# Graph attention with a mixture-of-experts tail: groups of two graphs instead of four, one PSUM bank per dense stage

**Profile.** The page is one execution under the profiler, slowest core; times in us unless marked ns, Lnnn a source line. Parts: engine busy times, 40 slices in busy tenths (PEclk is TensorE's granted clock), DMA queues, the critical chain, the costliest instruction groups (busy, mean ns, idle before and its releaser), DMA issues.

```text
span 2969.8 us, 45704 instructions
## 1 busy us (share of the span) xinstructions
PE 2391.3 (81%) x15374; PEld 1771.6 (60%) x15374; DVE 1678.6 (57%) x3630; ACT 1015.4 (34%) x1975; POOL 1889.1 (64%) x1899
## 2 busy tenths in 40 slices
PE   5637989999999999635796979787887979797967
PEld 2316777777777777523564656565565656565644
DVE  3552333333333333166777787777777777878733
ACT  2441111111111111031453635454544454453625
POOL 3217777777777777457675767676766666676702
PEclk9657999999999999858898989899998989898979
DMA  7544444444444444367545454555454555546400
GB/s 177 169 133 118 131 130 131 130 131 130 131 130 130 131 131 130 106 210 213 151 140 165 125 167 138 153 145 167 138 159 139 149 146 148 156 132 178 115 14 8
DMA packets 188540, 410.45 MB, mean 138 GB/s; under 512 B 32343, under 2 KB 103989, under 8 KB 187945
## 3 DMA queue, kind: packets, MB, share of 16 engines
q0 software_dynamic: 107328, 321.62, 37.6%
q1 hardware_dynamic: 79606, 79.37, 8.9%
q10 hardware_dynamic: 1442, 7.33, 1.0%
HBM read 370.16 MB, written 38.00 MB: 137 GB/s over the span
## 4 chain that ended last, share of the span: by engine, by line
PE 32%; DVE 9%; issue 7%; POOL 4%; ACT 2%; DMA 1%; DVEq 0%; ACTq 0%; POOLq 0%
PE banks L1843 22%; PE banks L1827 9%; POOL kv_rows L1549 3%; DVE kv_rows L1658 2%; DVE x_tile L1797 1%; DVE prod L1681 1%; POOL parts L1568 1%; DVE score_raw L1686 1%; PE banks L1815 1%; DMA kv_rows<-kv_table,kv_stage 1%; ACT parts L1636 1%; ACT wide L1635 1%; PE banks L1865 1%; ACT actT L1603 1%; DVE actT L1701 0%
## 5 line engine op out<-in xcount | busy, mean ns | idle before, releaser
L1549 POOL DMA_INDIRECT kv_rows<-kv_table,kv_stage x800 | 827.6, 1035 | 313.8 <-issue 209.7
L766 POOL DMA_INDIRECT rows<-hn_table,src_stage x800 | 758.1, 948 | 276.6 <-issue 240.9
L894 PE MATMUL banks<-w_parts,agg 128*125 128x384 f16 x4320 | 758.6, 333 | 0.0
L894 PEld LDWEIGHTS banks<-w_parts,agg 128*125 128x125 f16 x4320 | 588.0, 140 | 111.6
L1827 PE MATMUL banks<-kv_rows,hot_node 128*125 128x264 f32 x1600 | 447.1, 428 | 128.4 <-DVE kv_rows L1658 100.7
L823 DVE TENSOR_TENSOR agg<-banks,agg 128x450 f16<-128x450 f32 x200 | 125.2, 626 | 576.2 <-ACT agg L783 576.2
L1827 PEld LDWEIGHTS banks<-kv_rows,hot_node 128*125 128x125 f32 x1600 | 320.8, 208 | 212.8 <-issue 141.5
L1568 POOL TENSOR_TENSOR parts<-wide,parts 128x500 f16<-128x500 f32 x200 | 242.9, 1225 | 301.0 <-ACT parts L1636 300.3
L783 ACT ACTIVATE agg<-banks 128x450 f16<-128x450 f32 x200 | 111.7, 559 | 722.2 <-PE banks L880 722.2
L1635 ACT ACTIVATE wide<-banks,bn_bias,bn_scale 128x500 f32<-128x500 f32 x320 | 244.9, 765 | 233.5 <-PE banks L1843 229.2
L880 PE MATMUL banks<-hot,rows 128*128 128x108 f16 (+2 forms) x3200 | 214.8, 222 | 130.2 <-DMA rows<-hn_table,src_stage 130.2
(11 more groups left out here) (217 smaller groups left out, 2126.1 us busy)
## 6 DMA issues: line engine op xcount, KB each, us to landing
rows<-hn_table,src_stage POOLq DMA_INDIRECT x800, 4.0
kv_rows<-kv_table,kv_stage POOLq DMA_INDIRECT x800, 3.8
kv_table<-kvo SPq DMA_DIRECT2D x40, 250.0 KB
hot_nodeT<-turned_one_hots SPq DMA_DIRECT2D x80, 125.0 KB
relation_weights<-res SPq DMA_DIRECT2D x12, 576.0 KB
weights_back<-relation_weights SPq DMA_DIRECT2D x9, 768.0 KB, 9.6
x_in<-in_x POOLq DMA_DIRECT2D x10, 500.0 KB, 14.6
hn_table<-hl SPq DMA_DIRECT2D x10, 500.0 KB
```

Source lines behind the costliest of these rows:

```text
L766: p.indirect_dma_start(out=rows[b % RING][:, k, :], out_offset=None, in_=t["tab"], in_offset=bass.IndirectOffsetOnAxis(ap=stage[q][:, col: ...
L894: m = e.matmul(cps[g % 2][h][0:GN, 0:HC], agg[g % 2][:, pa, kc, r, :], w[:, r, kc, pw, h * HC:(h + 1) * HC], start=(first == 0), stop=(fir ...
L1549: p.indirect_dma_start(out=kv[b % RK][:, k, :], out_offset=None, in_=t["kv"], in_offset=bass.IndirectOffsetOnAxis(ap=stage[h][:, col:col + ...
```

**Old kernel.**

| what | value |
|---|---|
| median time of three runs | 2976.37 us (2973.31 to 2980.37) |
| profiled execution: time, span | 2971.82 us, 2969.8 us |
| granted TensorE clock, mean | 0.902 of full speed |
| busy: TensorE, VectorE, ScalarE, GpSimd | 2391.3, 1678.6, 1015.4, 1889.1 us |
| first and last start of the edge product (L1681) in `attend` | 1297.3 and 2826.8 us |
| start of the last store of rows | 2960.0 us |

**Task.**

```python
def _L0_gnn_ref(h, src, dst, etype, ...):
    hn = graph_norm(h, gn1_w, gn1_b, gn1_ms)
    Q = rel_graph_conv(hn, ...)      # K and V likewise: 9 relations, a sum over the edges of each node
    score = jnp.sum(K[src] * Q[dst], axis=-1, keepdims=True)
    score = jnp.exp(jnp.clip(score / sqrt(dh), -10.0, 10.0))
    wV = segment_sum(score * V[src], dst)
    z = segment_sum(score, dst)
    attn = (wV / (z + 1e-06)).reshape(N, D)
    h1 = attn @ O_w + O_b
    h2 = graph_norm(h1, gn2_w, gn2_b, gn2_ms)
    return jax.nn.relu(h2 @ ffn1_w + ffn1_b) @ ffn2_w + ffn2_b

def _L0_ffn_ref(x, ...):             # 8 experts of three layers
    w = softmax(x @ Wr + br)
    h = relu(bn1(einsum('bfd,edh->bfeh', x, W1) + b1))
    h = relu(bn2(einsum('bfeh,ehk->bfek', h, W2) + b2))
    y = einsum('bfeh,ehd->bfed', h, Wo) + bo
    return einsum('bfed,fe->bfd', y, w)

x = x + _L0_gnn_ref(layernorm(x), ...)
x = x + _L0_ffn_ref(layernorm(x), ...)
```

**Change tried.** A group is now two graphs (250 nodes, ten blocks, 20 half blocks). A dense result fits one bank: one for the front (projection to up), one for the row steps, one for each layer of the experts. The dense steps of one group are spread over the edges of the three groups that follow, by a table for each engine; the semaphores that count steps are split into three chains for each engine. The experts' sum starts from `x_tile` into a buffer of its own (`x_sum`), the sync engine loads the next rows once expert 0's sum has read the last ones, and its loads of graphs and rows and its stores come in a new order. Activations and matmuls that had 500 nodes now have 250, and there are twice as many of them.

```diff
-TG = 4
+TG = 2
...
-CHAIN = [f"l{n + 1}_{t - n}" for t in range(NX + 2) for n in range(3) if 0 <= t - n < NX]
-WHEN = {"attnT": 4, "o": 6, "up_0": 9, "up_1": 10, "down": 13, "rowsT": 16, "route": 18, "l1_0": 18, "l1_1": 19, "mixT": 20,
-        "l2_0": 21, "l1_2": 22, "l2_1": 23, "l3_0": 24, "bo_0": 24}
-for _n, _x in enumerate(CHAIN[6:]):
-    WHEN[_x] = 25 + _n * 14 // 18
-    if _n == 1:
-        WHEN["bo_1"] = WHEN[_x]
...
+HALVES = 2 * BS
+LAYERS = {f"l{n + 1}_{e}": 33 + 2 * e + 3 * n for e in range(NX) for n in range(3)}
+PE_AT = {"attnT": 4, "o": 7, "up_0": 17, "up_1": 19, "down": 23, "rowsT": 28, "route": 32, "mixT": 36, "bo": 40, **LAYERS}
+ACT_AT = {"attnT": 5, "o": 8, "gn_std": 11, "gn_hi": 14, "up_0": 18, "up_1": 20, "ln_std": 26, "rowsT": 29, "mix_exp": 34,
+          "mixT": 37, **{x: n + 1 for x, n in LAYERS.items() if x[:2] != "l3"}}
+DVE_AT = {"attnT": 6, "g_stats": 9, "g_sums": 10, "g_scale": 12, "g_out": 13, "g_low": 15, "x1": 24, "r_stats": 25, "r_out": 27,
+          "rowsT": 30, "logit": 33, "mix": 35, "mixT": 38, "bo": 41,
+          **{x: n + 2 for x, n in LAYERS.items() if x[:2] == "l2"}, **{x: n + 1 for x, n in LAYERS.items() if x[:2] == "l3"}}
+POOL_AT = {"up_0": 19, "up_1": 21, **{x: n + 2 for x, n in LAYERS.items() if x[:2] == "l1"}}
+in_order = lambda at: sorted(at, key=lambda x: at[x])
+FRONT = ("attnT", "o", "up_0", "up_1", "gn_std", "gn_hi", "g_stats", "g_sums", "g_scale", "g_out", "g_low")
+PE_OF = {x: [x] for x in in_order(PE_AT)}
...
-        xt = sb("x_tile", [GN, TG, D], F32)
+        xa = sb("x_tile", [GN, TG, D], F32)
+        xb = sb("x_sum", [GN, TG, D], F32)
         actT = sb("actT", [128, 2, KC, TT], F16)
-        gnT = sb("gnT", [128, 2, KC, TT], F16)
-        wide = sb("wide", [128, 4, TT], F32)
-        rows = wide[0:GN].rearrange("p a b -> p (a b)")[:, 0:TG * D].rearrange("p (g d) -> p g d", g=TG)
+        rowT = sb("rowT", [128, 2, KC, TT], F16)
+        wide = sb("wide", [128, 2, KC, TT], F32)
+        rows = sb("rows_normed", [GN, TG, D], F32)
+        wideb = sb("wide_experts", [128, 4, KC, TT], F32)
+        upper = sb("up_parts", [128, 2, 2, KC, TT], F16)
...
+        three = lambda n: {k: sem(f"{n}_{k}_steps") for k in ("front", "rows", "experts")}
+        PE, AC, DV, PO = (Chains(three(n), of) for n, of in (("tensor", PE_OF), ("scalar", ACT_OF), ("vector", DVE_OF),
+                                                             ("pool", POOL_OF)))
...
-        pair = [t["psum"][:, 4:6, :], t["psum"][:, 6:8, :], t["psum"][:, 0:1, :]]
-
-        PAIR = {"attnT": 0, "o": 1, "up_0": 0, "up_1": 1, "down": 0, "rowsT": 1, "route": 1, "mixT": 2, "bo_0": 2, "bo_1": 2}
...
+        BANK = {"front": ps[7], "rows": ps[0], "l1": ps[4], "l2": ps[5], "l3": ps[6]}
+        bank_of = lambda p: BANK["front" if p in FRONT else p[:2] if p[:2] in BANK else "rows"]
+        turned = lambda bk: bk[:, 0:KC * TT].rearrange("p (k t) -> p k t", k=KC)
...
+            def body(edges, *groups):
+                for slot in range(HALVES):
+                    if edges is not None:
+                        edges_step(edges, slot // 2, slot % 2)
+                    for age in (2, 1, 0):
+                        for p in in_order(at):
+                            if at[p] == slot + HALVES * age and groups[age] is not None:
+                                product(groups[age], p)
 
             if general:
                 with eng.Fori(0, NS) as i:
-                    schedule(i, None, product, late)
+                    for p in in_order(at):
+                        product(i, p)
                 return
-            schedule(None, lambda b, h: edges_step(0, b, h), None, late)
-            with eng.Fori(0, NS - 2) as i:
-                schedule(i, lambda b, h: edges_step(i + 1, b, h), product, late)
-            schedule(NS - 2, lambda b, h: edges_step(NS - 1, b, h), product, late)
+            body(0, None, None, None)
+            body(1, 0, None, None)
+            body(2, 1, 0, None)
+            with eng.Fori(0, NS - 4) as i:
+                body(i + 3, i + 2, i + 1, i)
+            body(NS - 1, NS - 2, NS - 3, NS - 4)
             for b in range(2):
                 for half in range(2):
                     edges_step(NS, b, half)
-            schedule(NS - 1, None, product, late)
+            body(None, NS - 1, NS - 2, NS - 3)
+            body(None, None, NS - 1, NS - 2)
+            body(None, None, None, NS - 1)
...
+                def load_rows(s):
+                    earlier(sp, s, DV, "l3_0_add")
+                    sp.sem_inc(ticks)
+                    sp.dma_start(xa[:], a["x"][bass.ds(s * TT, TT), :].rearrange("(g p) d -> p g d", p=GN)).then_inc(x_loaded, 16)
+                def store_rows(s):
+                    sp.wait_ge(*DV.at(s, f"l3_{NX - 1}_add"))
+                    sp.sem_inc(ticks)
+                    sp.dma_start(out[bass.ds(s * TT, TT), :].rearrange("(g p) d -> p g d", p=GN), xb[:]).then_inc(stored, 16)
...
-                    for k in range(TG + 2):
-                        load_graph(0, k)
-                    with sp.Fori(0, NS - 2) as s:
-                        ffn_rows(s, range(2, TG + 2))
-                    ffn_rows(NS - 2, range(2, TG + 2))
-                    ffn_rows(NS - 1, ())
+                    def around(e, last):
+                        load_graph(e, 1)
+                        load_rows(e - 2)
+                        if not last:
+                            load_graph(e + 1, 0)
+                    for s, k in ((0, 0), (0, 1), (1, 0), (1, 1), (2, 0)):
+                        load_graph(s, k)
+                    around(2, False)
+                    with sp.Fori(0, NS - 4) as s:
+                        around(s + 3, False)
+                        store_rows(s)
+                    around(NS - 1, True)
+                    store_rows(NS - 4)
+                    for s in (NS - 2, NS - 1):
+                        load_rows(s)
+                        store_rows(s - 1)
+                    store_rows(NS - 1)
+                sp.wait_ge(stored, 16 * (NS + 1))
...
+                    p.wait_ge(*AC.at(s, q))
+                    p.tensor_tensor(parts_of(q)[:, 1], wide_of(q), parts_of(q)[:, 0], ALU.subtract).then_inc(PO.sem(q), 1)
...
-                            v.activation(wide_of(p)[:, m], bk[:, m, 0:TT], ACT.Relu, scale=scale, bias=bias)
-                            v.activation(parts_of(p)[:, 0, m], bk[:, m, 0:TT], ACT.Relu, scale=scale, bias=bias).then_inc(AC.sem, 1)
...
+                            v.activation(wide_of(p)[:, m], turned(bk)[:, m], ACT.Relu, scale=scale, bias=bias)
+                            i = v.activation(parts_of(p)[:, 0, m], turned(bk)[:, m], ACT.Relu, scale=scale, bias=bias)
+                        inc(i)
...
+                        if e == 0:
+                            wait(DV, "mix_d")
+                            v.wait_ge(stored, 16 * s + 16)
+                        else:
+                            wait(DV, adds[adds.index(p + "_add") - 1])
+                            i = v.scalar_tensor_tensor(xb[:, g, :], bk[0:GN, g * D:(g + 1) * D], mixd[:, g, e:e + 1],
+                                                       (xa if e == 0 else xb)[:, g, :], ALU.mult, ALU.add)
...
+                    def free(eng, layer):
+                        if ex == 0:
+                            earlier(e, s, eng, layer(NX - 1))
+                        else:
+                            wait(eng, layer(ex - 1))
+                    if p in ("attnT", "rowsT"):
...
+                            free(AC, lambda n: f"{p[:2]}_{n}")
...
+                        for mm in range(KC):
+                            for k in range(KC):
+                                m = parts3(turned(bk)[:, mm], lambda pw: w(k, pw, m0 + mm), lambda pa: x(k, pa),
                                            k == 0, k == KC - 1)
```

More of the change, by code:

```diff
@@ L1231 @@
[L1231 to L1236, removed]
@@ new lines @@
+PE_OF = {x: [x] for x in in_order(PE_AT)}
+ACT_OF = {x: [x] for x in in_order(ACT_AT)}
+ACT_OF.update({"attnT": ["attnT_hi"], "o": ["o_out"], "rowsT": ["rowsT_hi"], "mixT": ["mixT_hi"]})
+DVE_OF = {x: [x + "_lo"] if x[:2] == "l2" else [x + "_add"] if x[:2] in ("l3", "bo") else [x] for x in in_order(DVE_AT)}
+DVE_OF.update({"attnT": ["attnT_lo"], "g_stats": ["gn_st"], "g_sums": ["gn_mv", "gn_a", "gn_b", "gn_c", "gn_d"],
+               "g_scale": ["gn_e", "gn_f", "gn_g", "gn_h"], "g_out": ["gn_out"], "g_low": ["gn_lo"],
+               "x1": ["x_bias", "x1"], "r_stats": ["ln_st", "ln_mv"], "r_out": ["ln_rstd", "ln_out"], "rowsT": ["rowsT_lo"],
+               "logit": ["logit", "lmax", "lsub"], "mix": ["lsum", "lrec", "mix"], "mixT": ["mixT_lo", "mix_d"]})
@@ new lines, with __init__, at, before @@
+POOL_OF = {x: [x + "_lo"] for x in in_order(POOL_AT)}
+class Chains:
+    def __init__(self, sems, of):
+        kind = lambda p: "front" if p in FRONT else "experts" if p[:2] in ("l1", "l2", "l3") else "rows"
```

(153 more changed lines are left out.)

121 lines of the change are left out of this document (46 added, 75 removed).

**After the run.** New time over old: 0.9297, so faster.

The changed kernel takes 2769.88 us (median) against 2978.37 us: a ratio of 0.9297, 95% interval 0.9277 to 0.9318. The forecast was 2790, between 2715 and 2880. (The 2978.37 is the median of four executions of the kernel before; the 2976.37 further up is that of three of them.) The 2769.88 is the median of four executions of which one was slow, 4496.12 us at a granted clock of 0.837, without a trace and so without a known cause; the other three took 2765.88, 2768.66 and 2771.10 us, and the ratio goes by them.

A forecast was written before the change was run, and what follows sets the result against it. TensorE was taken to set the pace, with some waits: 140 us per four graphs. Start 1297, blocks 54 + 130 + 1190 us, edges ending at 2671, then about 115 us: span 2786, time 2790 us, between 2715 and 2880.

The forecast's parts named there:

- The main cause: Dense steps over three groups' edges: removes most alternation between packed and slack halves, 159.5 us per four graphs becoming 140.
- The rival cause: GpSimd's stall behind ScalarE as main loss: 2750 to 2860 us without the spread, expected in a follow-up; no forecast chance.
- The 9.12 us: Issue time in the chain of waits, in the half with the serial chain, where TensorE waits and engines stall in order.
- Splitting the matmuls costs nothing: Dense matmuls on TensorE: two of 250 columns cost about what one of 500 does (211 ns), weight loads hidden.
- TensorE sets the pace at 132 us per four graphs: Steady blocks: TensorE's 123 us of work at full clock becomes 132 us at a clock of 0.93.
- GpSimd's 99.33 busy us of 150: GpSimd's recorded busy time in the kernel before, listed under the claim that no engine is full.
- VectorE at 126 us per four graphs: Steady blocks: VectorE's 121 us of work plus an estimated 5 us for doubled small instructions.
- The 140 us per four graphs: Steady pass: TensorE 132 us and VectorE 126, with some waits left, taken as 140 us, or 7.0 us a block.
- The rest of the sum: Span outside the steady rate: blocks start at 1297, early blocks 54 and 130 us, dense end about 115 us.
- The first thirty blocks: Start of the edge part: ten blocks with edges alone, 54 us at 5.4 each, and twenty partly filled, 130 us.
- The other 170: Steady blocks after the start: 7.0 us each, 1190 us, so that edges end at 2671.
- The dense part at the end: After the last edges: two and a half groups of half the size, still a serial chain, about 115 us, before 128.

**Why the prediction was right, and which of its steps missed.**

**The main cause: right.** The forecast said that the pass over four graphs has a packed half and a slack half, and that the spread over three groups evens them out. The kernel before did alternate, in each pass over four graphs, between a stretch packed with expert matmuls, where TensorE was full, and one with the serial chain attention, projection, graph norm, up, down and layer norm, where it wasn't. The change lays the front, the row steps and the experts of three different groups beside each other, so that the stretches have nearly the same load and each link of the chain has several half blocks of slack. Four graphs went from 159.5 to 137.2 us, and the edge part from 1529.5 to 1324.3 us, which is 205 of the 206 us by which the profiled span fell. With two-graph groups, their banks and buffers kept but the dense steps over one group's edges only, the kernel took 3194.75 us; over two 2874.87; over three 2769.88. The smaller groups cost time without the spread. How much of the slack was latency of the chain, and how much just a lack of dense matmuls there, wasn't separated. Slices of 20 us of the kernel before and of the changed one show what became even:

```profile
core 0: us, PE busy (x) PEld busy (x) DVE busy (x) ACT busy (x) POOL busy (x), PEclk, DMA share, GB/s
1750.00:1770.00 20.00, 13.62 (x67) 8.61 (x68) 15.13 (x23) 11.89 (x23) 9.87 (x9) 0.78 0.31 93
1770.00:1790.00 20.00, 14.08 (x89) 11.83 (x88) 15.46 (x26) 4.54 (x10) 14.46 (x15) 0.83 0.61 174
...
1830.00:1850.00 20.00, 20.00 (x122) 14.30 (x121) 14.90 (x20) 12.68 (x22) 13.20 (x11) 1.00 0.38 102
...
1890.00:1910.00 20.00, 15.08 (x64) 10.19 (x64) 17.57 (x43) 5.77 (x12) 13.61 (x14) 0.84 0.72 207
```
```profile
1770.00:1790.00 20.00, 17.57 (x114) 15.14 (x113) 19.62 (x48) 12.63 (x29) 16.18 (x15) 0.84 0.65 186
...
1830.00:1850.00 20.00, 18.84 (x147) 16.45 (x145) 19.68 (x41) 16.87 (x38) 16.51 (x16) 1.00 0.60 178
1850.00:1870.00 20.00, 16.86 (x118) 14.26 (x119) 19.66 (x40) 12.11 (x29) 16.66 (x14) 0.91 0.61 180
...
1890.00:1910.00 20.00, 20.00 (x162) 18.05 (x161) 19.71 (x33) 15.68 (x35) 16.72 (x16) 1.00 0.59 166
```

In the eight slices from 1750 to 1910 us, of which four are shown for each kernel, TensorE is busy 13.62 to 20.00 us before and 16.86 to 20.00 after, VectorE 13.80 to 17.57 before and 18.17 to 19.90 after. TensorE's granted clock is 0.78 to 1.00 before, 0.84 to 1.00 after; in both it's lowest in slices where the engine wasn't full, and those became few (means over 150 us: 0.90 and 0.97).

**The rival cause.** In the kernel before GpSimd stood before its low parts until ScalarE had the high ones, and its gathers behind them (118.6 us in 800). The 9.12 us that the forecast read as a wait of the serial chain lie there, between a gather and a low part on GpSimd. With GpSimd's low parts left out of the kernel before, so that it only gathered, that kernel took 2930.09 us instead of 2978.26: the stall, together with GpSimd's share of the dense work, was worth 48 us, and 160 of the 208 us remained to be won. Four graphs took 154.2 us there, still with full and slack stretches by turns.

**Splitting the matmuls costs nothing: right.** Twelve matmuls of 250 columns take 1.28 us here, 107 ns each, half of the 211 ns of 500 columns:

```profile
1764.19 1.28 PE banks L1899 x12
```

The Trainium skill, page "TensorE: Matmul & The Clock Gate", section "Back-to-back issue gap", has N / 2.4 + 2.5 ns for a single matmul of N columns at full clock, which gives 106.7 and 210.8 ns; the traces, twelve in a row, agree. The same section also states about 131 ns at 512 columns for a sustained stream; the 211 ns for 500 columns here are against it.

**TensorE sets the pace at 132 us per four graphs: wrong.** With a third of the dense matmuls left out ten blocks still took 68.4 us instead of 68.6. GpSimd sets the pace. In 800 us of the changed kernel it's busy 672 us (gathers 531.3, low parts 140.5), stands 120 us in gaps between gathers, and waits for other engines only 8:

```profile
L1589 POOL DMA_INDIRECT kv_rows<-kv_table,kv_stage x467 | 531.3, 1138 | 128.5 <-issue 120.3 <-PE banks L1883 7.3
...
L1605 POOL TENSOR_TENSOR parts<-wide_experts,parts 128x500 f16<-128x500 f32 x94 | 113.2, 1205 | 2.6 <-ACT parts L1678 0.9
...
L1605 POOL TENSOR_TENSOR up_parts<-wide,up_parts 128x500 f16<-128x500 f32 x24 | 27.3, 1139 | 0.0
```

(Busy us, mean ns, then the idle time before the instructions and what ended it.) Part of that queue is instructions made longer, by VectorE's work beside them at least in part (below). An estimate from usual durations, the medians 0.956 us for a gather and 1.147 for a low part of an expert layer, and the means 1.139 for one of up and 0.28 for a gap, gives 40 x 1.236 + 8 x 1.147 + 2 x 1.139 = 60.9 us for ten blocks, so that about 8 of the 68.6 us are lengthening. Without it GpSimd's queue would be shorter than TensorE's 64 busy us (139.98 of 150, mean of six stretches).

The forecast read GpSimd's 99.33 busy us of 150 as room. The gaps between gathers (102.7 us in 800 before, or 19.3 in 150) are time of its queue too: that makes 118.6 of 150, or 126 us per four graphs, and 135 after the change, since a gather then takes 1138 instead of 1032 ns:

```profile
L1549 POOL DMA_INDIRECT kv_rows<-kv_table,kv_stage x400 | 412.9, 1032 | 152.5 <-issue 102.7 <-PE banks L1827 46.6
```

With GpSimd's low parts left out of the changed kernel ten blocks took 66.3 us instead of 68.6, and GpSimd waited 157.4 us in 800 for TensorE (busy 143.04 of 150).

**VectorE at 126 us per four graphs: too low, for a reason not in the sum.** It's recorded busy 145.44 of 150 us, 133 per four graphs. Much of the increase is waiting inside instructions. The low part of the second expert layer (min, median, max in ns) in the changed kernel, and with GpSimd's subtractions gone:

```profile
L1842 DVE TENSOR_TENSOR parts<-wide_experts,parts x160: 657/678/3221, 1455.8 to 2752.1; 128x500 f16<-128x500 f32 x160
```
```profile
L1842 DVE TENSOR_TENSOR parts<-wide_experts,parts x160: 661/678/752, 1455.8 to 2709.4; 128x500 f16<-128x500 f32 x160
```

The median is the same, but from 1600 to 2400 us the mean is 1410 ns in the changed kernel, was 851 in the kernel before, and is 679 with GpSimd's subtractions gone:

```profile
L1842 DVE TENSOR_TENSOR parts<-wide_experts,parts 128x500 f16<-128x500 f32 x94 | 132.6, 1410 | 0.0
L1790 DVE TENSOR_TENSOR parts<-wide,parts 128x500 f16<-128x500 f32 x80 | 68.0, 851 | 96.3 <-ACT parts L1636 96.3
L1842 DVE TENSOR_TENSOR parts<-wide_experts,parts 128x500 f16<-128x500 f32 x97 | 65.9, 679 | 10.5 <-ACT parts L1678 10.5
```

For the 16 of them in four graphs, 1410 instead of 851 ns is 9 of the 12 us of increase. The Trainium skill, page "SBUF — State Buffer", section "SBUF: two separate sides", describes an exclusive lock on a port pair that VectorE and GpSimd share, held for a whole instruction; a VectorE instruction with two SBUF inputs, as this one, takes it against a GpSimd instruction that reads SBUF. The traces agree in both directions: this subtraction is longer beside GpSimd's, and the mean gather fell from 1138 to 1101 ns when VectorE's low part of the second expert layer was cut to 8 elements. The mean gather was shorter still, 1056 ns, when GpSimd only gathered; why, no run shows.

**The 140 us per four graphs, 2% above the measured 137.2,** came out near because two misses cancelled: the clock was 0.97 to 1.00 in the steady stretches, not 0.93, which alone would have made TensorE's share 125 us and the forecast lower, and GpSimd's full queue put the limit higher. That the sum came near is thus in part luck.

**The rest of the sum.** The first thirty blocks were forecast at 184 us and took 164: the 31st edge product starts at 1463.0 us, the first at 1299.2. The other 170 were forecast at 7.0 us and took 6.87 each, 23 us less together. The dense part at the end was forecast at 115 us, down from 128 us that the forecast took for the kernel before. Counted like the forecast, from one block after the last edge product starts, it was about 135 us before (from about 2835) and is 134 after (from about 2630): the 128 was too low, and nothing was saved there. TensorE is busy there 44.66 of 50 us (2650 to 2700), and with a third of the dense matmuls left out the part was 13 us shorter, so that much of it is matmul time and not latency. The first block starts 2 us later than forecast. That makes -20 - 23 + 19 + 2 = -22 us, the difference between the span forecast, 2786, and the one measured, 2764.2.

**What stays open.** Banks, buffers and group size weren't separated from each other; and a spread with four-graph groups, whose 500-node results take two banks each, wasn't tried. The reordered loads weren't tried alone; in 1600 to 2400 us no wait for the query or one-hot loads is listed before or after.

**What to carry to other kernels.**

Where one static order interleaves a stream with a long serial chain, look at short slices, not at the mean: full slices beside slack ones at a low clock suggest spreading the chain over several rounds of the stream, with the stages of different groups side by side. Here smaller groups paid only with that spread. Count an engine's queue time, gaps between its gathers included, before calling another engine the limit, and expect VectorE and GpSimd to lengthen each other's instructions once both are dense.

**What the runs showed of the hardware.**

Recorded busy time can hold waiting: one subtraction of 500 elements per partition took 657 to 3221 ns with GpSimd subtracting beside it, and 661 to 752 without. Even cut to 8 elements, with a median of 168 ns, it still took 510 ns on average beside GpSimd. The gap between two gathers on GpSimd (its "issue" time by its count) was 0.28 to 0.34 us in the kernel before, in the changed one, and with work taken from TensorE, VectorE or GpSimd.
